# Input and weights laid out by feature on the host, loads moved between queues, one constant made in the next stage

## The edit

The host hands x over by feature, so it is loaded straight into `XT`; the transposes, their copies and the buffer `xin` go. The other inputs are laid out on the host as they stand in SBUF, so most loads with small pieces become plain ones, and 16 loads of `proj` become one. Tiles of x go on SyncE's queue; the conditions, modulation weights and `w0` go on ScalarE's. The conditions' exponential stands right behind the first square on ScalarE, and what VectorE does with it stands before its first normalisation. `Hhi` is made by VectorE, `hf` by GpSimd. Five banks hold centred tiles in place of three. GpSimd makes `spread` in the attention, behind its weights, and not in the preparation. One table load at the start of the attention goes.

```diff
+        bqkv = sb("bqkv", [P, 2 + P])
+        bqk, bv = bqkv[:, 0:2], bqkv[:, 2:2 + P]
...
-            cT, ce = tb("cT", [P, 2, NB]), tb("ce", [P, 2, NB])
+            ce = tb("ce", [P, 2, NB])
             wm = tb("wm", [P, 2, 6 * P])
-            xin = tb("xin", [P, NU, 4, P])
...
-            psT, psMod, cen, var = bank[0:2], bank[2], bank[3:6], bank[6:8]
-            names = ("zero", "const", "mods", "load", "wo", "cw", "ce", "silu", "mod", "dve", "w", "xt", "xtd", "cen", "sq",
+            psMod, cen, var = bank[0], bank[1:6], bank[6:8]
+            N_CEN = len(cen)
...
-                    load("mods", cT[:, 0, :], c0.rearrange("b k -> k b"))
-                    load("mods", cT[:, 1, :], c1.rearrange("b k -> k b"))
-                    load("mods", wm[:, 0, :], wmod0[:, :])
-                    load("mods", wm[:, 1, :], wmod1[:, :])
-                    load("mods", bo[:, 0:1], out_b[:].unsqueeze(1))
-                    load("mods", bo[:, 1:2], b_out1[:].unsqueeze(1))
-                    load("load", w0[:], qkv_w[:, :])
-                    for i in range(2):
-                        load("load", bqk[:, i:i + 1], qkv_b[P * i:P * (i + 1)].unsqueeze(1))
-                    load("load", bv[:], qkv_b[2 * P:3 * P].partition_broadcast(P))
-                    upto(sp, "zero", 1)
-                    for h in range(NH):
-                        load("load", projbd[HD * h:HD * (h + 1), MF * h:MF * (h + 1)], proj[h])
+                    for u in range(NU):
+                        sp.dma_start(XT[:, cols(u)], x[:, cols(u)]).then_inc(s_x[u], 16)
+                    load("load", bqkv[:], qkv_b[:, :])
+                    load("load", projbd[:], proj[:, :])
                     load("wo", Wo0[:], out_w[:, :])
 
                     def load_ahead(which, dst, src):
@@ -280,11 +272,11 @@
                         for k, n in enumerate(NBLK):
                             load_ahead("wq", wq_n[0:n, (3 * i + k) * P:(3 * i + k + 1) * P], w[P * k:P * k + n, :])
                     load_ahead("wq", wq_n[:, 6 * P:QW], w_down[:, :])
-                    load_ahead("ew", wu_f.rearrange("p (e h) -> p e h", h=HH), Wup.rearrange("e d h -> d e h"))
-                    load_ahead("ew", bg[:], bgate.rearrange("(k a) h -> (a h) k", a=4))
-                    load_ahead("wg", wg_f.rearrange("p (e h) -> p e h", h=HH), Wgate.rearrange("e d h -> d e h"))
-                    load_ahead("wg", Wd[:], Wdown.rearrange("(k a) h d -> (a h) k d", a=4))
-                    load_ahead("wg", bu[:], bup.rearrange("(k a) h -> (a h) k", a=4))
+                    load_ahead("ew", wu_f, Wup[:, :])
+                    load_ahead("ew", bg[:], bgate[:, :])
+                    load_ahead("wg", wg_f, Wgate[:, :])
+                    load_ahead("wg", Wd[:].rearrange("p k d -> p (k d)"), Wdown[:, :])
+                    load_ahead("wg", bu[:], bup[:, :])
                     sp.wait_ge(s_["wo"], 16 + n_load["wo"])
...
-                    nc.gpsimd.memset(projbd[:], 0.0).then_inc(s_["zero"], 1)
-                    upto(pool, "zero", 1)
...
                     step(nc.gpsimd.memset(tiny[:], 1e-12))
                     step(nc.gpsimd.memset(ones16[:], 1.0))
-                    step(nc.gpsimd.memset(spread[:], 1.0))
-
-                    for part in range(2):
-                        v = spread[E * part:E * part + E, :, :].rearrange("p k (a c) -> p k a c", c=HH)
-                        step(nc.gpsimd.affine_select(out=v, in_=v, compare_op=ALU.is_equal, fill=0.0, base=0,
-                                                     pattern=[[-4, EBLK], [-1, 4], [0, HH]], channel_multiplier=1))
-                    assert step.n == N_CONST
-                    nc.gpsimd.memset(wq_n, 0.0).then_inc(s_ahead["wzero"], 1)
                     step = Chain(pool, s_ahead["preset"], first=FIRST)
                     step(nc.gpsimd.memset(v1[:], 0.0))
                     for j in range(2):
                         rows = slice(P // 2 * j, P // 2 * j + P // 2)
                         step(nc.gpsimd.memset(v1[rows, :, j, :, :, HD:HD + 1], 1.0))
-
+                    nc.gpsimd.memset(wq_n, 0.0).then_inc(s_ahead["wzero"], 1)
+
+                    def h_full(u):
+                        b = u // 2
+                        upto(pool, "dve", 4)
+                        upto(pool, "xn", u + 1)
+                        upto(pool, "lo", u - 3)
+                        nc.gpsimd.tensor_scalar(hf[u % 4][:], xn[u][:], mod[:, 0, 1, b:b + 1], mod[:, 0, 0, b:b + 1],
+                                                ALU.mult, ALU.add).then_inc(s_["h"], 1)
+
+                    for u in range(NU):
+                        h_full(u)
...
-                    def h_high(u):
-                        b = u // 2
-                        upto(act, "xn", u + 1)
...
-                        nc.scalar.activation(Hhi[:, cols(u)], xn[u][:], ACT.Identity, bias=mod[:, 0, 0, b:b + 1],
-                                             scale=mod[:, 0, 1, b:b + 1]).then_inc(s_["hi"], 1)
-
...
+                    load("cond", cond[:], conds[:, :])
+                    load("mods", wm[:, 0, :], wmod0[:, :])
+                    load("mods", wm[:, 1, :], wmod1[:, :])
+                    load("load", w0[:], qkv_w[:, :])
                     nc.scalar.preload_act_table_set("natural_log_exp_and_others")
-                    for i in range(NU):
-                        act.dma_start(xin[:, i], x_t[4 * i:4 * i + 4].rearrange("s p d -> p s d")).then_inc(s_x[i], 16)
                     for u in range(NU):
                         square(u)
+                        if u == 0:
+                            act.wait_ge(s_["cond"], 16 + n_load["cond"])
+                            nc.scalar.activation(ce[:], cT, ACT.Exp, scale=-1.0).then_inc(s_["ce"], 1)
                         if u > 0:
                             inverse_root(u - 1)
-                        if u == 2:
-                            act.wait_ge(s_["mods"], 16 + n_load["mods"])
-                            nc.scalar.activation(ce[:], cT[:], ACT.Exp, scale=-1.0).then_inc(s_["ce"], 1)
-                        if u > 3:
-                            h_high(u - 4)
                     inverse_root(NU - 1)
-                    for u in range(NU - 4, NU):
-                        h_high(u)
...
-                    def columns(u):
+                    def centre(u):
                         pe.wait_ge(s_x[u], 32)
-                        upto(pe, "xtd", u - 1)
-                        for c in range(4):
-                            t = nc.tensor.transpose(psT[u % 2][:, c * P:(c + 1) * P], xin[:, u, c, :], ident[:])
-                        t.then_inc(s_["xt"], 1)
-
-                    def centre(u):
                         upto(pe, "cw", 1)
-                        upto(pe, "xtd", u + 1)
-                        upto(pe, "xn", u - 2)
-                        nc.tensor.matmul(cen[u % 3], centre_w[:], XT[:, cols(u)], start=True,
+                        upto(pe, "xn", u - N_CEN + 1)
+                        nc.tensor.matmul(cen[u % N_CEN], centre_w[:], XT[:, cols(u)], start=True,
                                          stop=True).then_inc(s_["cen"], 1)
 
                     def variance(u):
@@ -391,12 +371,11 @@
 
                     upto(pe, "const", N_FIRST)
                     for u in range(NU):
-                        columns(u)
+                        centre(u)
                         if u > 0:
-                            centre(u - 1)
-                        if u > 1:
-                            variance(u - 2)
-                        if u == 5:
+                            variance(u - 1)
+                        if u == 4:
+                            pe.wait_ge(s_["mods"], 16 + n_load["mods"])
                             upto(pe, "silu", 1)
                             for l in range(2):
                                 for j in range(6):
@@ -404,28 +383,21 @@
                                     m = nc.tensor.matmul(psMod[:, n:n + NB], wm[:, l, j * P:(j + 1) * P], cT[:, l, :],
                                                          start=True, stop=True)
                             m.then_inc(s_["mod"], 1)
-                    centre(NU - 1)
-                    variance(NU - 2)
                     variance(NU - 1)
 
...
-                    def columns(u):
-                        upto(dve, "xt", u + 1)
-                        nc.vector.tensor_copy(XT[:, cols(u)], psT[u % 2]).then_inc(s_["xtd"], 1)
-
                     def normalise(u):
                         upto(dve, "rs", u + 1)
-                        nc.vector.tensor_tensor(xn[u][:], cen[u % 3], rs[u % 4][:], ALU.mult).then_inc(s_["xn"], 1)
-
-                    def h_full(u):
+                        nc.vector.tensor_tensor(xn[u][:], cen[u % N_CEN], rs[u % 4][:], ALU.mult).then_inc(s_["xn"], 1)
+
+                    def h_high(u):
                         b = u // 2
                         upto(dve, "xn", u + 1)
-                        upto(dve, "lo", u - 3)
```

(112 more changed lines are left out.)

## What the kernel has to compute

```python
mod = (_silu(L0_c) @ L0_wmod).reshape(L0_c.shape[0], 6, 1, -1)
sa, ca, ga, sb, cb, gb = (mod[:, 0], mod[:, 1], mod[:, 2], mod[:, 3], mod[:, 4], mod[:, 5])
...
h = _layernorm(x, axis=-1) * (1 + ca) + sa
x = x + ga * _L0_attn_ref(h, L0_attn_qkv_w, L0_attn_qkv_b, L0_attn_out_w, L0_attn_out_b, L0_attn_proj)
...
# _L0_ffn_ref: 64 experts of width 32; the routing weights fs are spread over the 32 columns of each expert
h = jax.nn.silu(up) * gate * fs[:, :, None]
```

## The kernel as it stood

| what | us |
|---|---|
| median of 3 runs | 931.71 |
| lowest and highest | 929.18 to 933.88 |
| profiled execution, its own time | 930.65 |
| its span | 928.9 |
| preparation, to the attention's first matmul | 47.3 |
| TensorE busy in the span | 776.3 |
| VectorE busy in the span | 704.0 |
| GpSimd busy in the span | 221.0 |

### Profiler output for the unedited kernel

One profiled execution on the slowest core, in us unless ns is written; L12 is line 12 of the kernel. 1 busy time (PEld: TensorE's weight loads), 2 busy tenths in 40 slices (PEclk: granted clock), 3 DMA queues, 4 the chain that ended last, 5 costly groups with the idle time before them and its releaser, 6 DMA issues. The chain is left out here.

```text
span 928.9 us, 26459 instructions
## 1 busy us (share of the span) xinstructions
PE 776.3 (84%) x10706; PEld 442.8 (48%) x10706; DVE 704.0 (76%) x1344; ACT 465.2 (50%) x805; POOL 221.0 (24%) x187
## 2 busy tenths in 40 slices
PE   5588998989978755889997987999999778768985
PEld 3266776766656522333443432334334365535552
DVE  4625555788999969999969687688888644669994
ACT  4545666756656523556776891211111225557762
POOL 8050010100110011000003683333333100007661
PEclk9769999999999966999998999999999989998998
DMA  6500000000000000556783858788888300000000
GB/s 185 116 20 4 5 5 5 5 4 5 4 4 4 4 2 28 219 218 249 283 299 130 330 181 353 268 273 279 273 271 266 108 1 1 1 1 1 34 24 35
DMA packets 46628, 104.42 MB, mean 112 GB/s; under 512 B 9968, under 2 KB 20016, under 8 KB 46384
## 3 DMA queue, kind: packets, MB, share of 16 engines
q1 hardware_dynamic: 42288, 100.68, 31.0%
q10 hardware_dynamic: 4224, 2.10, 0.8%
HBM read 53.48 MB, written 48.23 MB: 109 GB/s over the span
## 5 line engine op out<-in xcount | busy, mean ns | idle before, releaser
L1320 PE MATMUL bank<-RS,Wd 128*128 128x512 f32 x256 | 130.9, 602 | 9.6 <-DVE RS L1383 9.3
L1383 DVE TENSOR_TENSOR RS<-so_ug,bank 128x512 f32<-128x512 f32 x128 | 84.1, 672 | 24.6 <-PE bank L1306 13.1
L986 ACT ACTIVATE att_qk<-bank 128x512 f32<-128x512 f32 x128 | 66.8, 602 | 51.5 <-PE bank L756 51.5
L1285 POOL TENSOR_TENSOR so_ug<-so_ug 128x512 f32<-128x512 f32 x48 | 62.4, 1300 | 108.7 <-DMA so_ug<-hidden 108.7
L1320 PEld LDWEIGHTS bank<-RS,Wd 128*128 128x128 f32 x256 | 47.0, 191 | 59.8 <-DVE RS L1383 29.0
L1626 POOL TENSOR_TENSOR so_made<-so_ug 128x512 f32<-128x512 f32 x23 | 35.6, 1561 | 160.0 <-DVE bank L1829 150.3
L1650 ACT ACTIVATE so_ug<-bank,bu 128x512 f32<-128x512 f32 x80 | 54.7, 683 | 18.5 <-PE bank L57 18.4
L55 PE MATMUL bank<-Hhi,Wgh 128*128 128x512 f16 x128 | 49.7, 388 | 9.2 <-DVE so_made L1781 9.0
L1081 DVE TENSOR_TENSOR att_am<-bank,causal 128x512 f32<-128x512 f32 x32 | 22.0, 689 | 45.5 <-PE bank L793 45.2
L995 ACT ACTIVATE att_kt<-bank 128x512 f32<-128x512 f32 x64 | 34.7, 595 | 30.2 <-PE bank L767 30.2
L493 DVE TENSOR_TENSOR att_sorting<-att_sorting 128x256 f32<-128x256 f32 x103 | 49.8, 484 | 0.0
(11 more groups left out here) (420 smaller groups left out, 1898.6 us busy)
## 6 DMA issues: line engine op xcount, KB each, us to landing
so_ug<-hidden SPq DMA_DIRECT2D x48, 768.0 KB, 5.0
hidden<-so_off SPq DMA_DIRECT2D x48, 512.0 KB, 2.9
hidden<-so_made SPq DMA_DIRECT2D x80, 256.0 KB, 2.0
so_ug<-hidden SPq DMA_DIRECT2D x16, 512.0 KB, 4.2
prep_xin<-in_L_attn_x_dram ACTq DMA_DIRECT2D x8, 256.0 KB, 7.8
out_dram<-ff_xo SPq DMA_DIRECT2D x8, 256.0 KB, 2.0
so_other<-so_key SPq DMA_DIRECT2D x2, 512.0 KB, 5.6
prep_wm<-in_L_wmod_dram SPq DMA_DIRECT2D x2, 384.0 KB, 5.6
```

Of the source, the lines that this page charges most:

```text
L986: nc.scalar.activation(qk[t % 2][:, r, :, :].rearrange("p a l -> p (a l)"), psF[r], ACT.Relu).then_inc(s_["fe"], 1)
L1285: nc.gpsimd.tensor_tensor(u, u, g, ALU.mult).then_inc(s_pp, 1)
L1320: nc.tensor.matmul(psY[j][:, :], Wd[:, n, :], hh[n % 4][:], start=False, stop=n == EBLK - 1).then_inc(s_dn[n % 4], 1)
L1383: nc.vector.tensor_tensor(hh[i][:], pg[four % 2][:, i if four % 2 else i // 2 * 3 + i % 2, :], psW[k % 4][:, :], ALU.mult).then_inc(s_hh[k ...
```

## A guess before measuring

The preparation's chain sets its length, VectorE the limit: 8.6 us gained up to the modulation matmuls, some 4 us after, 12.5 us together, less about 1 us lost in the attention; 920 us predicted, range 913.5 to 926.

## On the chip

The edit saved 0.69% of the run time.

The changed kernel took 928.03 us (median of 20 runs, 923.32 to 933.46); the kernel before, run beside it on the same chips, 933.36 (20 runs, 928.26 to 941.58). The medians differ by 5.3 us; the ratio, which is formed over all runs, is 0.9931, with a 95% interval of 0.9912 to 0.9949: 6.4 us less, between 4.8 and 8.2. The profiled execution of the changed kernel took 928.15 us, its span is 926.4.

What follows compares the result with a forecast made beforehand.

Steps and rivals of the forecast that it cites:

- 12.5 gained in the preparation: Preparation: the attention was to start at about 35 us, not 47.28, through an earlier, shorter chain.
- VectorE's small addition is held by GpSimd's clearing of v1: Preparation: the addition on the conditions took 4.97 us beside the clearing; after, clearing from about 6 to 13 us holds it.
- the modulation matmuls start at 13.5 us: Preparation: matmuls were to start at about 13.5 us in place of 22.10, 8.6 us gained.
- 18 to 19 us follow from there to the last Hlo, with VectorE as the limit: Preparation, from the modulation matmuls' start: 18 to 19 us in place of 22.6, VectorE staying the limit.
- GpSimd's hf takes 0.77 us a tile: Preparation: hf, moved to GpSimd, was to take about 0.77 us a tile beside VectorE's Hhi.
- spread in the attention costs about 1 us: Attention: spread falls into GpSimd's idle 37.29 us but can hold up VectorE's small operations in one chunk, about 1 us lost.
- the dropped table load gives nothing: Start of the attention: the 1.28 us load ended before ScalarE had work, so dropping it gains nothing.
- only the preparation and the start of the attention change: Whole kernel: the change was to touch only these two; beyond the preparation's gain, about 1 us lost in the attention.
- the preparation's length moves the whole rest: Barrier ending the preparation: what the preparation saves, 12.5 us, was to move everything behind it forward.

Runs made afterwards that it cites:

- all three drawn-out kernels: Changed kernel, repeated clearings added at its preparation's end, against the kernel before: otherwise unaltered 1.0057; spread and table load put back 1.0040; table load alone put back 1.0037.

## Looking back

### Why the prediction was wrong

**The main cause of the measured outcome** is the shorter preparation. In the profiled pair the modulation matmuls start 7.2 us sooner, since VectorE's small addition on the conditions and the GpSimd clearing that holds it both come earlier, and from there to the last Hlo it takes 18.0 us in place of 22.6, so the attention starts 11.6 us sooner. With everything behind the preparation left out, the kernel took 43.94 us in place of 55.17 (11.2 us less by the medians, 10.1 by the means). The whole kernel gained only 6.4 us (4.8 to 8.2): some 4 us (10.1 less 6.4) are missing behind the preparation.

The forecast was 11.7 us less than 931.71, the median of three runs: 12.5 gained in the preparation, about 1 lost in the attention. Twenty runs of the kernel before gave 933.36. So of the 8.0 us between the forecast 920 and the measured 928.03, 1.7 come from the starting point, which is chance; the rest is the gain, which was 5.3 us between these medians in place of 11.7.

**That VectorE's small addition is held by GpSimd's clearing of v1: right, and shown.** In the kernel before, the addition took 0.16 us in place of 4.97 with the clearing made to wait, and 0.16 again with spread made later, so that the clearing was over before it. In the changed kernel the clearing ran from 5.79 to 12.72 us and held the addition until 12.74, as forecast (6 to 13). The Trainium skill, "SBUF — State Buffer", section "Who interferes with whom", says that VectorE in a mode that uses two ports and GpSimd exclude each other for a whole instruction, and counts tensor_scalar among the operations that can be in such a mode; the trace agrees, with 4.97 and 4.69 us for additions that take 0.16 alone.

**That the modulation matmuls start at 13.5 us: some 1.5 us too early.** They started at 14.95, because TensorE still had a centring and a variance to finish ahead of them; the gain at this point was 7.2 us, not 8.6.

**That 18 to 19 us follow from there to the last Hlo, with VectorE as the limit: right in the number, in part by luck.** It was 18.0 us, and the attention started at 35.73, forecast at about 35. But VectorE was busy for only 13.8 of the 18.0. It stood idle for 2.91 us in one piece until ScalarE had an inverse root, whose centred tile had waited on TensorE behind the 24 modulation matmuls.

**That GpSimd's hf takes 0.77 us a tile: wrong for the last ones.** Beside VectorE's Hhi and Hlo the last two took 2.43 and 2.51 us, and the last Hlo waited 0.66 us. The same section of the Trainium skill says that a VectorE instruction with two inputs in SBUF contends with a GpSimd instruction that reads SBUF; Hlo is one, and the trace agrees, though it does not tell Hlo's part from that of Hhi.

**That spread in the attention costs about 1 us: not in the end.** It stretched two of VectorE's small operations from 0.16 and 0.17 to 1.02 and 2.23 us, and the third chunk's masked product came 1.0 us later than before (8.37 us behind the second's, not 7.40). That was made up at once: the fourth chunk's masked product started 33.5 to 34.1 us behind the attention's first matmul in the four profiled executions with spread there, 33.4 to 35.3 in the five without. The kernel before, with this part of the change alone, gained 3.7 us (1.2 to 6.3) with a preparation that was 4.5 us shorter. That the dropped table load gives nothing is borne out: in the kernel before ScalarE stood idle for another 1.51 us behind the load, until TensorE had a first tile for it.

**The step that failed is that only the preparation and the start of the attention change.** The sum put all that stands behind the preparation at a loss of about 1 us; 2 to 4 us are lost there. And of the 12.5 us that the preparation was to gain, 1 to 2 are missing in the preparation itself.

That the preparation's length moves the whole rest held, as far as the runs can tell. The changed kernel with its preparation drawn out from 35.7 to 48.5 us took 11.8 us more than the changed kernel (1.0057 against 0.9931 of the kernel before); with spread and the table load put back, drawn out from 37.7 to 48.2, it took 10.3 us more (1.0040 against 0.9930); each of these is sure to within some 4 us. But at nearly the old length of the preparation all three drawn-out kernels were slower than the kernel before, by 3.5 to 5.3 us, and their preparations were only 1.9 us longer than the mean of two executions of the old one (46.4). So 2 to 4 us are lost in what follows a changed preparation, however long that is.

In the preparation, 11.6 us were gained in the profiled pair, not 12.5, and alone 10.1 by the means: two of six executions of the changed one took 47.2 and 47.5 us, the others 43.4 to 44.3. The old one varies as well: the same instructions took 47.3 us in one profile and 45.5 in another (with the buffers moved by 32 bytes), in which TensorE's granted clock was still at its full rate during the 24 modulation matmuls (2.84 us in place of 3.96).

The profiled pair shows 9.1 us lost behind the preparation, more than the timed runs do, because the rest does not last the same from execution to execution. Nine profiled executions with the same TensorE work there took 881.6 to 890.9 us for it, the kernel before by chance the least; the four with the old preparation averaged 886.5, the five with the changed one 888.9, which is no difference beyond their spread. The attention alone took 300.9 to 306.7, and the two last stages each had two lengths (see the last section).

**What stays open** is what takes these 2 to 4 us; no run put them into one place. Spread in the attention is not seen to cost anything, nor is the dropped table load: with both put back the drawn-out kernel was still 3.7 us (0.8 to 6.7) slower than the kernel before. The 32 bytes by which most buffers moved are not the cause (done alone to the kernel before, ratio 0.9994, 0.9972 to 1.0015). The new layout and queues of the loads were not put back alone and remain possible. So does the clock: over 20 executions of the changed kernel the mean granted clock went from 0.929, with a span of 931.8 us, to 0.950, with 922.1. That the changed kernel is granted less of it than the kernel before was not shown.

### What to carry to other kernels

Look for tiny VectorE operations that take as long as what is left of a GpSimd instruction beside them: they are held, and all that depends on them is late. Making GpSimd's instruction wait was worth 2.7 us here, and moving away what stood ahead of it 3.7. A stage's gain, read from one profile of each kernel, is not the kernel's gain: the same TensorE work behind it varied by 9 us here, nearly as much as the stage gained, so draw the stage out to its old length again and time that, or time the stage alone. A constant that GpSimd made in an idle stretch of a later stage cost nothing that could be measured here, though it stretched two small operations.

### What the runs showed of the hardware

The same stage lasts two different times with TensorE's granted clock. The second layer as a whole, first of the changed kernel, then of the changed kernel with spread and the table load put back (columns: busy time of TensorE, its weight loads, VectorE, ScalarE, GpSimd, with counts; then the mean granted clock, the share of DMA, GB/s):

```profile
741.80:926.40 184.60, 148.31 (x660) 92.78 (x660) 127.73 (x222) 100.16 (x162) 51.46 (x26) 0.91 0.03 12
```

```profile
745.00:927.10 182.10, 145.62 (x660) 91.76 (x660) 127.86 (x222) 100.59 (x162) 51.49 (x26) 0.93 0.03 12
```

The instructions are the same in number, VectorE and ScalarE are busy for the same time, and TensorE is busy 2.7 us longer at a mean clock of 0.91 than at 0.93. Of nine profiled executions five took 182.1 to 182.4 us at 0.93, four 184.6 to 185.6 at 0.91. One of these four, at 185.0 us, has the preparation of the kernel before with spread made later, so the longer one does not come with the changed preparation alone.

GpSimd is held as VectorE is: its multiplication and addition on a 128x512 tile took 0.77 us alone and 2.43 to 2.51 us while VectorE made Hhi and Hlo.

The length of the experts' stage goes with the same holding, and not with the clock: the stage lasted 190.4 us in one execution at a mean of 0.98, 187.8 in another at 0.95. With the same 211 instructions VectorE was busy for 144.0 to 146.9 us in the five executions of 187.5 to 188.1 us, and for 147.6 to 149.8 in the four of 189.7 to 191.2. Its modulation of a 128x512 tile takes 0.55 us there, and up to 1.65 where it meets one of GpSimd's products of 1.27 us, which start when their transfers land.
